# A windowed-attention block: the value product in four calls per batch, one probability buffer, the inverse turned by a matmul

### What does this kernel compute?

```python
# x: (8, 1024, 256) float32; 16 heads of 16; windows of 64 tokens every 128, plus one global token
h = layernorm(x) * (1 + ca) + sa
q, k, v = h @ Wq + bq, h @ Wk + bk, h @ Wv + bv
aw = einsum('bwqhd,bwkhd->bwhqk', qw, kw) * scale      # local windows
ap = softmax(aw)
ctx = einsum('bwhqk,bwkhd->bwqhd', ap, vw)             # the product that mix computes
x = x + ga * (concat(gctx, local) @ Wo + bo)
h = layernorm(x) * (1 + cb) + sb
x = x + gb * ffn(h)                                    # sign weights, gelu, 256 -> 1024 -> 256
```

### What was edited?

mix is called once per slot (m = 0 to 3) and not once per two slots; each call does the two head pairs of its slot, that is two of the four column groups. Its calls stand at four places of the iteration. prob_t holds one slot where it held two, and ScalarE's wait for mix_done before the copies is gone. turn_inverse uses a matmul with the identity where it used a transpose.

```diff
--- before.py
+++ after.py
@@ -194,7 +194,7 @@
         row_max = sb("row_max", [P, 2, 8])
         row_sum = sb("row_sum", [P, 2, 2, 16])
         row_inv = sb("row_inv", [P, 2, 32])
-        prob_t = sb("prob_t", [P, 2, 2, 512])
+        prob_t = sb("prob_t", [P, 2, 512])
         inv_wide = sb("inv_wide", [P, 2, HALF])
         inv_t = sb("inv_t", [P, HALF])
         ctx_full = sb("ctx_full", [P, 2, EC, HALF])
@@ -521,22 +521,23 @@
                                                    ident[:])
                     done.then_inc(turned_full, 1)
 
-            def mix(b, c, par_b):
-
-
-                pe.wait_ge(turned_copied, pair(b, 2 * c) + 2)
-                if c == 0:
+            def mix(b, m, par_b):
+
+                n, c = pair(b, m), m // 2
+                pe.wait_ge(turned_copied, n + 1)
+                if m == 0:
                     taken("V0", b)
                     taken("V1", b)
-                if positive(2 * b + c):
+                if m % 2 == 0 and positive(2 * b + c):
                     pe.wait_ge(ctx_done, 2 * b + c)
                 for p in range(4):
                     for par in range(2):
-                        for j in range(4):
+                        for j2 in range(2):
+                            j = 2 * (m % 2) + j2
                             tok = slice(p * P + par * WIN, p * P + (par + 1) * WIN)
                             done = nc.tensor.matmul(mixed[32 * j:32 * j + 32, tok],
                                                     v_diag[:, par_b, 2 * p + par, 4 * c + j, :],
-                                                    prob_t[:, j // 2, j % 2, tok], start=True, stop=True)
+                                                    prob_t[:, j2, tok], start=True, stop=True)
                 done.then_inc(mix_done, 1)
 
             def turn_inverse(b, c):
@@ -544,7 +545,8 @@
                 bank = ring_bank(f"I{c}", b)
                 pe.wait_ge(inv_spread, 2 * b + c + 1)
                 for p in range(4):
-                    done = nc.tensor.transpose(bank[:, p * P:(p + 1) * P], inv_wide[:, c, p * P:(p + 1) * P], ident[:])
+                    done = nc.tensor.matmul(bank[:, p * P:(p + 1) * P], inv_wide[:, c, p * P:(p + 1) * P], ident[:],
+                                            start=True, stop=True)
                 done.then_inc(stage_full, 1)
 
             def window_out(b, par, two):
@@ -708,7 +710,7 @@
                     scores(b, 1)
                 if prev:
                     turn_inverse(b - 1, 1)
-                    mix(b - 1, 1, 1 - par)
+                    mix(b - 1, 3, 1 - par)
                 if isinstance(b, int) and b == NB:
                     global_out()
                 if cur:
@@ -728,6 +730,9 @@
                 if prev:
                     window_out(b - 1, 1 - par, 0)
                 if cur:
+                    mix(b, 0, par)
+
+                if cur:
                     turn_probs(b, 1)
                 if nxt:
                     project(b + 1, "K0", WK, 0)
@@ -739,7 +744,7 @@
                     global_scores(b + 1, 1 - par)
                 if cur:
                     global_flip(b)
-                    mix(b, 0, par)
+                    mix(b, 1, par)
 
                 if cur:
                     turn_probs(b, 2)
@@ -756,6 +761,8 @@
                     global_hop_back(b + 1)
                 if last:
                     mean_w2()
+                if cur:
+                    mix(b, 2, par)
                 if last:
                     global_values()
 
@@ -867,11 +874,9 @@
             def copy_turned(b, m):
 
                 n = pair(b, m)
-                if m % 2 == 0 and positive(2 * b + m // 2):
-                    act.wait_ge(mix_done, 2 * b + m // 2)
                 for j2 in range(2):
                     act.wait_ge(turned_full, 2 * n + j2 + 1)
-                    done = nc.scalar.copy(prob_t[:, m % 2, j2, :], turned[j2][:])
+                    done = nc.scalar.copy(prob_t[:, j2, :], turned[j2][:])
                 done.then_inc(turned_copied, 1)
 
             def iteration(b, par):
@@ -1048,7 +1053,7 @@
 
                 n, bank, nth = ring_use(f"I{c}", b)
                 dve.wait_ge(stage_free[bank], nth)
-                dve.wait_ge(mix_done, 2 * b + c + 1)
+                dve.wait_ge(mix_done, pair(b, 2 * c + 2))
                 nc.vector.tensor_tensor(ctx_full[:, par, c, :], mixed[:], inv_t[:], ALU.mult).then_inc(ctx_done, 1)
 
             def gate_out(b, par, two):
```

### Where does the old version spend its time?

The page is one execution under the profiler, slowest core; times in us unless marked ns, Lnnn a source line. Parts: engine busy times, 40 slices in busy tenths (PEclk is TensorE's granted clock), DMA queues, the critical chain, the costliest instruction groups (busy, mean ns, idle before and its releaser), DMA issues. The chain is left out here.

```text
span 600.3 us, 14356 instructions
## 1 busy us (share of the span) xinstructions
PE 524.8 (87%) x5104; PEld 445.2 (74%) x5104; DVE 442.4 (74%) x1057; ACT 371.7 (62%) x588; POOL 293.9 (49%) x269
## 2 busy tenths in 40 slices
PE   2596998989898989899770779999999999999997
PEld 2475776768687777777650559999999999999997
DVE  2728798878788888767942588787777887777862
ACT  2324786777767776857410776666766667777750
POOL 0500526363544444433541556666666666666642
PEclk9978999999999999999886799999999999999999
DMA  9702033342516076504123111222212222222112
GB/s 223 193 2 72 12 102 86 105 118 71 148 36 183 6 206 230 141 11 121 31 71 106 61 45 35 81 80 79 75 59 68 79 79 79 79 79 79 36 35 71
DMA packets 52192, 52.07 MB, mean 87 GB/s; under 512 B 3608, under 2 KB 51376, under 8 KB 52152
## 3 DMA queue, kind: packets, MB, share of 16 engines
q1 hardware_dynamic: 49800, 50.06, 28.6%
q10 hardware_dynamic: 2352, 1.47, 1.1%
HBM read 34.72 MB, written 16.79 MB: 86 GB/s over the span
## 5 line engine op out<-in xcount | busy, mean ns | idle before, releaser
L1602 PE MATMUL bank<-signs,act_hi 128*128 128x256 f32 x512 | 124.1, 281 | 0.5 <-DVE act_lo L1700 0.4
L1602 PE MATMUL bank<-signs,act_lo 128*128 128x256 f32 x512 | 124.0, 281 | 0.0
L1643 ACT ACTIVATE bank<-bank,ffn_small 128x512 f32<-128x512 f32 x128 | 95.1, 754 | 38.3 <-PE bank L1590 38.3
L1590 PE MATMUL bank<-f_h_hi,signs 128*128 128x512 f32 x256 | 105.1, 410 | 6.1 <-POOL f_h_lo L1743 3.5
L1700 DVE TENSOR_TENSOR act_lo<-bank,act_hi 128x512 fp32r<-128x512 f32 x128 | 86.8, 690 | 30.8 <-ACT bank L1643 28.6
L1590 PE MATMUL bank<-f_h_lo,signs 128*128 128x512 f32 x256 | 102.1, 399 | 0.0
L1602 PEld LDWEIGHTS bank<-signs,act_hi 128*128 128x128 f32 x512 | 96.5, 189 | 3.8 <-DVE act_lo L1700 1.2
L1602 PEld LDWEIGHTS bank<-signs,act_lo 128*128 128x128 f32 x512 | 96.6, 189 | 2.5
L1641 ACT ACTIVATE act_hi<-bank,ffn_small 128x512 fp32r<-128x512 f32 x64 | 50.2, 784 | 34.9 <-PE bank L1590 34.9
L1766 POOL TENSOR_TENSOR y<-y,y_tmp 128x256 f32<-128x256 f32 x64 | 47.3, 739 | 33.9 <-DVE y_tmp L1709 33.9
L1698 DVE CAST act_hi<-bank 128x512 fp32r<-128x512 f32 x64 | 43.8, 684 | 24.7 <-ACT bank L1643 24.7
(11 more groups left out here) (175 smaller groups left out, 1167.2 us busy)
## 6 DMA issues: line engine op xcount, KB each, us to landing
x_pair<-x_between SPq DMA_DIRECT2D x16, 512.0 KB, 3.9
out<-y SPq DMA_DIRECT2D x15, 512.0 KB, 2.9
x_pair<-in_x SPq DMA_DIRECT2D x24, 256.0 KB, 3.9
x_win<-in_x SPq DMA_DIRECT2D x16, 256.0 KB, 4.0
x_between<-x_win SPq DMA_DIRECT2D x16, 256.0 KB
x_rest<-in_x SPq DMA_DIRECT2D x8, 256.0 KB
x_between<-x_rest SPq DMA_DIRECT2D x8, 256.0 KB
f_gate_now<-gates_between SPq DMA_DIRECT2D x16, 128.0 KB, 3.7
```

What stands on the lines that cost most here:

```text
L1590: done = nc.tensor.matmul(hidden[f % 4][:], w1_sign[:, e, f * P:(f + 1) * P], h[:, par, e, :], start=e == 0 and h is h_hi, stop=e == EC - ...
L1602: done = nc.tensor.matmul(result[t % 2][:, 0:E], a[:, par, f, t * P:(t + 1) * P], w2_sign[:, f, :], start=f == 0 and a is act_hi, stop=f = ...
L1643: nc.scalar.activation(bank, bank, ACT.Gelu, scale=alpha1[:, f:f + 1], bias=bias1[:, f:f + 1]).then_inc(gelu_done, 1)
```

### How fast was the old version?

| | before |
|---|---|
| profiled execution, time | 602.16 us |
| its span | 600.3 us |
| PE (TensorE matmul) busy | 524.8 us, 87%, 5104 instructions |
| PEld (TensorE weight load) busy | 445.2 us, 74% |
| DVE (VectorE) busy | 442.4 us, 74% |
| ACT (ScalarE) busy | 371.7 us, 62% |
| POOL (GpSimd) busy | 293.9 us, 49% |
| mean granted TensorE clock | 0.966 of full speed |

### What was expected?

The prediction took TensorE to pace the span: mix +2.0 and the inverse +0.43 us twice, together +2.85 us a batch, +23 us in eight, less 10 us absorbed by waits, net +13 us, to 615 us, range 605 to 624.

### What happened to the run time?

The edit cost 2.8% of the run time.

| | before | after |
|---|---|---|
| median of 4 runs | 602.39 us (596.36 to 604.47) | 617.79 us (614.36 to 618.53) |
| ratio | | 1.0275, 95% interval 1.0228 to 1.0324 |
| profiled execution, time / span | 602.16 / 600.3 us | 622.26 / 620.4 us |
| PE busy | 524.8 us, 5104 instructions | 550.0 us, 5168 instructions |
| DVE, ACT, POOL busy | 442.4, 371.7, 293.9 us | 440.4, 372.4, 293.8 us |

Only TensorE's work grew. The ratio is taken over all 29 executions of the changed kernel on record. Of these 22 took 614.36 to 619.33 us, at a mean granted clock of 0.966 to 0.972, and seven took 620.95 to 622.32 us, all at 0.961.

A forecast was written before the change was run, and what follows sets the result against it.

The forecast's parts named there:

- its likeliest case: Whole kernel: 615 us; slower by over 2% was given chance 0.54, within 2% 0.42, faster by over 2% 0.04.
- TensorE paces the attention phase: Attention batches: TensorE runs almost without a break, 31.7 us a batch; added work shows, less what falls into its waits.
- Mix costs +2.0 us a batch: Mix calls: two column groups in flight give 28 ns a record, near 1.0 us a call, four calls instead of two.
- The inverse costs 0.43 us more a call: turn_inverse, twice a batch: 4 transposes of 0.43 us become eight records of about 107 ns, +0.43 us.
- The waits absorb 10 us: TensorE's waits: 6.7 us ahead of scores(b,3) and 3.4 of 5.6 us for the global exponential come off.
- ScalarE's dropped wait for mix_done brings nothing: ScalarE: the waits for mix_done that go away ended nothing; no gain counted.
- The strongest other side: Mix: two groups keep 14 ns a record, waits swallow the inverse, following work starts sooner: 601 us; no separate chance given.
- the predicted 13 us: Whole kernel: net growth, 23 us of added TensorE work in eight batches less 10 us absorbed by waits.

### Why was the prediction right, and where it was thin?

The prediction was 615 us, slower by 2.1% in its likeliest case, against 617.79 us and 2.75% (2.3 to 3.2) measured. Its mechanism holds for most of the time added; it missed one cost altogether, and gave another wholly to the column groups that is in part the number of calls.

The main cause: each of the four mix calls now keeps two of TensorE's four column groups at work, so that 32 records (a float32 matmul is two) take as long, 1.02 us, as 64 did. Successive records to different groups start 6 to 7 ns apart and a group takes its next one after 56 ns, so that four groups give 14 ns a record and two give 28. Two orders of the loop in the unchanged call show that it is the groups: with two alternating, the call went from 1.03 to 1.72 us and the kernel 1.0% slower; with one, to 3.11 us and 4.8% slower. With the mix change alone (the inverse still a transpose) the kernel was 2.43% slower, 2.0 to 2.9, which is most of the 2.75%; an idle that does not come from mix, told below, is in both.

The Trainium skill, "TensorE: Matmul & The Clock Gate", Part 3, says that matmuls on different tiles of the array run concurrently, with starts about 4 ns apart. This trace agrees on the concurrency and has 6 to 7 ns.

Point by point:

- TensorE paces the attention phase, and what is added to it shows less what its waits absorb. Right. A batch grew from 31.7 to 33.6 us, and no other engine's work moved by more than 2 us over the whole span.
- Mix costs +2.0 us a batch, 28 ns a record. Right: busy time 17.9 to 34.8 us, 2.1 us for each of 8 batches. The prediction gave it to the column groups; a smaller part belongs to the number of calls. With four calls a batch that each kept four groups, mix was busy 21.8 us and the kernel 0.66% (0.42 to 0.90) slower. That is 3.9 of the 16.9 us. The halved groups are most of the rest: two groups in the unchanged calls made mix 12.2 us busier.
- The inverse costs 0.43 us more a call. A little small: TensorE was busy 7.7 us more, 0.48 a call, and not 6.9. Both prices behind the difference were low. The 4 transposes took 0.59 us to the start of the next group (213.49 to 214.08 in the kernel before) and not 0.43, the 8 records 0.99 to 1.09 us and not 0.86; and the prediction's 107 ns a record is not half of window_out's 226, which is 113.
- The waits absorb 10 us: all 6.7 of the wait for prob and 3.4 of that for g_score. Measured 5.4 and 3.5, with 1.3 for inv_wide besides. Which waits, and that they depend on where the work stands, was right. It is why the inverse alone moved the time by 0.2% (-0.3 to 0.7) though it gave TensorE 7.7 us more to do: the waits for prob and g_score behind it shrank from 6.7 and 5.6 us to 2.8 and 2.1. In the changed kernel mix(b,0) had already used most of the first: with the mix change alone it stood at 2.3 us.
- ScalarE's dropped wait for mix_done brings nothing. Nothing in the trace speaks against it; it was not tried alone.
- The strongest other side, that pairs of groups keep the pace of four, is refuted: two groups ran at 28 ns a record.

The missing term is the program code. The profiled execution of the changed kernel has an idle of 4.4 us on TensorE that no engine releases, at the first transposes of the loop's second pass. The clock fell to 1.2 GHz within the idle (0.68 of full speed in its mean) and stayed there for some 4 us of work after it:

```profile
144.00:148.00 4.00, 4.00 (x27) 2.96 (x20) 3.25 (x10) 3.70 (x7) 1.88 (x2) 1.00 0.01 4
148.00:153.40 5.40, 1.07 (x33) 0.91 (x32) 4.86 (x12) 0.47 (x1) 3.73 (x3) 0.75 0.69 198
153.40:156.80 3.40, 3.31 (x16) 3.32 (x17) 0.00 (x0) 1.17 (x2) 0.00 (x0) 0.50 0.75 201
```

(Stretches of the changed kernel: us, then busy time of PE, PEld, DVE, ACT, POOL, then granted clock, DMA share, GB/s.) That batch took 40.0 us and its neighbour 33.6: 4.4 us of idle and 2 of slow clock. The idle was 4.1 us in the kernel with the mix change alone and 2.2 us with the inverse alone. It does not come from their work: 64 harmless instructions put ahead of the loop of the old kernel brought it too, 0.9 us, and raised the instruction fetches from 26 to 35, the number of all three. The kernels that only reordered mix, or cut its calls with four groups kept, had 26 fetches and no idle. Inside the loop's second pass, from 150 to 205 us, the kernels with 26 fetched nothing at all, and those with 35 fetched 6 or 7 times, which fits code that the old kernel still had at hand and the others had to fetch again.

The Trainium skill, "Runtime: NRT & Kernel Launch", Instruction fetch mechanics, states that a taken branch to code that is not at hand forces a fetch before execution goes on. Idle and fetch count at the loop's second pass agree with it.

What sets its size is not shown, but the traces point at the data transfers. The DMA engines moved nothing during the idle of 0.9 us, 109 GB/s during that of 2.2, 223 during that of 4.1 and 248 during that of 4.4. That the fetch waits behind those transfers would explain it; no run moved the transfers to try it.

How large the idle is in an ordinary execution stays open too. Each size above is from one profiled execution. That of the changed kernel took 622.26 us, one of seven in 29 at 621 to 622 us where the others took 614 to 619; with the mix change alone the execution with 4.1 us of idle was the quickest of four; and moving the loop alone cost 0.16% (-0.1 to 0.4). With the idle left out, the account of the trace gives 15.3 us (16.9 + 7.7 - 5.4 - 3.5 - 1.3 + 0.9). The medians differ by 15.4 us and the ratio of 1.0275 makes 16.5, so the predicted 13 us fell short by 2 to 4 us, of which 0.8 is the inverse and 0.9 mix. It came out inside its range without the idle, and how much of the idle the ordinary execution pays is what the record can't say: the closeness is in part luck.

### What carries over to other kernels?

When small matmuls are packed into parts of the array, count for each call how many column groups it keeps going, not how many matmuls it has: here two calls of half the work cost twice what one call over all four groups did. Before pricing work added to the busiest engine, look what stands right behind it: ahead of a wait longer than itself it was nearly free, and a second addition ahead of the same wait was not. And look at the count of instruction fetches, and at where they fall, before and after any edit to code in or ahead of a loop.

### What did the runs show of the hardware that was not expected?

- The column groups have a round of 56 ns for a float32 record with 64 columns, with starts of 6 to 7 ns inside it; the pace per record, 14, 28 or 56 ns, follows from it. At a passage to free groups a call gained about 0.2 us (3.55 us from first start to last by 56 ns a record, against 2.96 us with three passages).
- A cut of a call cost 0.13 us by the timeline, but 3.9 us (2.5 to 5.4) over 16 cuts in the whole kernel, 0.24 us each.
- Sixty-four instructions ahead of the loop changed the number of instruction fetches from 26 to 35, those in the second pass (150 to 205 us) from none to 7, and opened an idle on TensorE at that pass.
- After 4.4 us without work the granted clock was 0.50, 1.2 GHz; 8 transposes then took 1.96 us and not 1.09. With the inverse alone TensorE stood still for 2.2 us and was at work again when the clock fell: it was 0.50 from 142.8 to 146.0 us. After the 0.9 us idle of the kernel with the moved loop it stayed at 1.00.
